# Projections: a shorter wait ahead of the queries' products, and VectorE's second parts in two pairs

## What was changed

`products_of(0, 2)`, the queries' products of chunk c, waits until VectorE has made the two second parts of the queries of chunk c-1 (r1 at 4c - 2), where it waited for all four (4c). The loop over second parts leaves `split` and becomes a step of its own, run for the two queries and then for the two keys. In B `combine_chunk` stands between the two pairs; in A nothing stands between them, so that VectorE's order there is as it was.

```diff
--- before.py
+++ after.py
@@ -381,19 +381,26 @@
                             last = nc.vector.tensor_tensor(vs[:, half, :, t, :, 0:HD], src[:, t],
                                                            bv[:, :].rearrange("p (g h d) -> p g h d", g=G, d=HD), ALU.add)
                     last.then_inc(s["v_ready"], 1)
-                    for m, (prod, rows, col) in enumerate(tensors):
-
-                        dve.wait_ge(s["q1"], M * c + (M if A and m > 1 else m + 1))
-                        first, second = parts[0:rows, m, 0, :].bitcast(F32), parts[0:rows, m, 1, :]
-                        if col is None:
-                            last = nc.vector.tensor_tensor(second, pR[prod][0:rows, :], first, ALU.subtract)
-                        else:
-                            last = nc.vector.scalar_tensor_tensor(out=second, in0=pR[prod][0:rows, :], scalar=bcol[0:rows, col:col + 1],
-                                                                  in1=first, op0=ALU.add, op1=ALU.subtract)
-                        last.then_inc(s["r1"], 1)
+
+                def second_parts(begin, past):
+                    def step(c, half, b):
+                        for m in range(begin, past):
+
+                            prod, rows, col = tensors[m]
+                            dve.wait_ge(s["q1"], M * c + (M if A and m > 1 else m + 1))
+                            first, second = parts[0:rows, m, 0, :].bitcast(F32), parts[0:rows, m, 1, :]
+                            if col is None:
+                                last = nc.vector.tensor_tensor(second, pR[prod][0:rows, :], first, ALU.subtract)
+                            else:
+                                last = nc.vector.scalar_tensor_tensor(out=second, in0=pR[prod][0:rows, :], scalar=bcol[0:rows, col:col + 1],
+                                                                      in1=first, op0=ALU.add, op1=ALU.subtract)
+                            last.then_inc(s["r1"], 1)
+                    return step
 
                 bias_columns(dve)
-                chunks(dve, [(1, norm), (0, split)] + ([] if A else [(2, combine_chunk)]), loop=A)
+
+                chunks(dve, [(1, norm), (0, split), (0, second_parts(0, 2))] + ([] if A else [(2, combine_chunk)])
+                       + [(0, second_parts(2, M))], loop=A)
 
             @block.scalar
             def _(act):
@@ -490,7 +497,8 @@
                 def products_of(first, past):
 
                     def step(c, half, b):
-                        wait(pe, s["r1"], M * c)
+
+                        wait(pe, s["r1"], M * c - (M - 2 if past == 2 else 0))
                         for k in range(first, past):
                             wT, at, rows = products[k]
                             for d in range(2):
```

## What the kernel has to compute

```python
x = x + attn_a(layernorm(x), ...)   # 16 heads, 4 groups of keys and values, relative positions
x = x + ffn(layernorm(x), ...)      # 32 experts, top 1, capacity 320
x = x + attn_b(layernorm(x), ...)   # 16 heads of keys and values, with biases
x = x + ffn(layernorm(x), ...)
# x: 8 x 1024 x 256, float32. Both attentions begin with the projections:
q, k, v = h @ Wq.T + bq, h @ Wk.T + bk, h @ Wv.T + bv    # h = layernorm(x); attn_a has no biases
```

## Baseline

| | us |
|---|---|
| Time, median of 3 runs (4719.28 to 4721.83) | 4719.45 |
| Profiled execution, its own time | 4735.39 |
| Span of its trace | 4733.7 |
| Projections A, first to last matmul, about | 38 to 198 |
| Projections B, first to last matmul, about | 2587 to 2782 |

### One profiled run, no edit

The page is one execution under the profiler, slowest core; times in us unless marked ns, Lnnn a source line. Parts: engine busy times, 40 slices in busy tenths (PEclk is TensorE's granted clock), DMA queues, the critical chain, the costliest instruction groups (busy, mean ns, idle before and its releaser), DMA issues. The chain is left out here.

```text
span 4733.7 us, 85687 instructions
## 1 busy us (share of the span) xinstructions
PE 4273.1 (90%) x30186; PEld 2259.5 (48%) x30186; DVE 3331.0 (70%) x7282; ACT 2962.5 (63%) x5602; POOL 1234.0 (26%) x1568
## 2 busy tenths in 40 slices
PE   7699999999999999978697978999999999975991
PEld 4355555555555555537465543333333333355661
DVE  5477777777777777737223669999999999945223
ACT  3257777777777777755112427888888888854110
POOL 0044444444444444416101321000000000025005
PEclk9889999999999999988798979999999999987996
DMA  6788888888888888836454862222222222233555
GB/s 186 215 275 268 266 270 272 266 270 264 272 271 269 268 267 266 268 110 209 142 181 131 296 191 50 67 70 71 63 68 70 64 66 69 52 133 115 168 179 153
DMA packets 597662, 846.56 MB, mean 179 GB/s; under 512 B 67895, under 2 KB 477487, under 8 KB 597272
## 3 DMA queue, kind: packets, MB, share of 16 engines
q1 hardware_dynamic: 582776, 805.84, 56.2%
q0 software_dynamic: 12288, 32.80, 2.3%
q10 hardware_dynamic: 2208, 2.90, 0.3%
HBM read 466.57 MB, written 375.41 MB: 178 GB/s over the span
## 5 line engine op out<-in xcount | busy, mean ns | idle before, releaser
L958 ACT ACTIVATE Aa_probs<-Aa_pE 128x512 f32<-128x512 f32 x2048 | 1120.3, 604 | 446.3 <-PE Aa_pE L776 400.9
L880 DVE TENSOR_REDUCE Ba_nm<-Ba_pM 128x1 f32<-128x1024 f32 x1024 | 1236.7, 1222 | 77.9 <-PE Ba_pM L799 70.4
L958 ACT ACTIVATE Ba_probs<-Ba_pE 128x512 f32<-128x512 f32 x2048 | 1112.4, 596 | 162.9 <-PE Ba_pE L753 44.6
L883 DVE TENSOR_REDUCE Aa_mpart<-Aa_pM 128x1 f32<-128x512 f32 x1024 | 704.8, 688 | 399.2 <-PE Aa_pM L811 388.3
L811 PE MATMUL Aa_pM<-attend_k,attend_q 62*128 62x512 f32 (+3 forms) x2688 | 839.6, 397 | 3.0 <-DVE Aa_mpart L890 1.5
L799 PE MATMUL Ba_pM<-attend_k,attend_q 62*128 62x512 f32 x2048 | 759.7, 452 | 23.1 <-DMA attend_q<-q_parts 19.6
L753 PE MATMUL Ba_pE<-attend_q,attend_k 64*128 64x512 f32 x2048 | 749.5, 445 | 0.0
L839 PE MATMUL Ba_pO<-Ba_probs,Ba_vals 128*32 128x256 f32 x8192 | 656.1, 392 | 40.4 <-ACT Ba_probs L958 40.4
L761 PE MATMUL Aa_pE<-attend_q,attend_k 64*128 64x512 f32 (+3 forms) x2048 | 648.8, 376 | 5.1 <-DMA attend_q<-maxima 3.7
L761 PEld LDWEIGHTS Aa_pE<-attend_q,attend_k 64*128 64x128 f32 x2048 | 336.4, 184 | 510.1 <-ACT Aa_probs L958 491.2
L839 PE MATMUL Aa_pO<-Aa_probs,Aa_vals 128*32 128x512 f32 x4096 | 546.3, 605 | 9.4 <-ACT Aa_probs L958 6.9
(11 more groups left out here) (243 smaller groups left out, 4781.7 us busy)
## 6 DMA issues: line engine op xcount, KB each, us to landing
Aa_bias<-relative_rows SPq DMA_DIRECT2D x512, 384.0 KB, 5.8
relative_rows<-Aa_relsb SPq DMA_DIRECT2D x512, 382.0 KB, 5.6
attend_q<-q_parts SPq DMA_DIRECT2D x768, 64.0 KB, 2.9
attend_k<-ka_parts SPq DMA_DIRECT2D x186, 128.0 KB, 5.9
attend_k<-kb_parts SPq DMA_DIRECT2D x186, 128.0 KB, 4.5
q_parts<-Ap_parts SPq DMA_DIRECT2D x32, 512.0 KB, 3.1
attended<-Aa_osb SPq DMA_DIRECT2D x64, 256.0 KB, 6.3
vb<-Bp_vs SPq DMA_DIRECT2D x32, 512.0 KB, 3.7
```

Source lines behind the costliest of these rows:

```text
L880: nc.vector.reduce_max(nm[:, u % 2, at:at + 1], both, AX.X, negate=True).then_inc(s["max_free"], 1)
L883: nc.vector.reduce_max(mpart[:, u % 2, at, 0:1], first, AX.X).then_inc(s["max_free"], 1)
L958: nc.scalar.activation(probs[:, g % 2, HEADS[n], :], pE[:, at_ring["s", g, n] % RING, :], ACT.Exp).then_inc(s["pe_free"], 1)
```

## A guess before measuring

TensorE's own work was taken to bound each chunk of projections B once its 1.07 us wait went: about 15 us over 15 or so chunks, 0 to 1 us in A; 4719.5 - 15 = 4704.5 us, between 4700 and 4712.5 us.

## Timing with the edit

The edit saved 0.53% of the run time.

The changed kernel takes 4696.69 us (median of 5 runs, 4691.49 to 4699.25), the kernel before 4721.83 us timed in turn with it (5 runs). The ratio is 0.9947, with a 95% interval from 0.9932 to 0.9961: faster by 25 us, of an interval from 18 to 32 us.

A forecast was written before the change was run, and what follows sets the result against it.

The forecast's parts named there:

- the mechanism named for projections B: Projections B: `combine_chunk` moves into VectorE's 1.60 us idle hole, the norm starts earlier, TensorE's 1.07 us wait goes; 15 to 16 us.
- projections A: Projections A: the 0.93 us wait of the queries' products only moves ahead of the transposes; 0 to 1 us gained.
- TensorE's own work of 12.48 - 1.07 = 11.41 us: Projections B: TensorE's work per chunk, above VectorE's chain of about 10.9 us, so TensorE sets the period.
- The feared limit: Projections B: stores no faster than DMA share 0.85, period near 12.0 us, gain about 6 us, 4713 us; within 0.2%: chance 0.17.

## Review

### Why the prediction was right or wrong

The kernel was forecast to go from 4719.5 to 4704.5 us, with a range from 4700 to 4712.5 us; it went to 4696.69 us, 25 us less than the 4721.83 us of the kernel before timed beside it, and not 15 us less. The direction and the mechanism named for projections B hold, and B gave most of it: 18 of the 25 us. The step that failed is projections A, put at 0 to 1 us, which gave about 7 us. B's 18 us alone would have left the time in the range: with the new order of VectorE alone, and the old wait, the kernel took 4704.84 us.

**Main cause, projections B: right, the size a little low.** The forecast was that TensorE waits 1.07 us in each chunk for normalized rows, that they come late because VectorE adds the experts' rows between the keys' second parts and the norm, and that this addition (1.66 us) fits into the hole ahead of the keys' second parts. With the new order alone the kernel took 4704.84 us in place of 4722.21 us, and projections B ran with TensorE busy 100 of 100 us (91.45 before), as in the changed kernel. The period, from one chunk's transposes to the next's, fell from 12.48 to 11.20 us; with the shorter wait alone it stayed at 12.48 us. The step that was mis-sized is "TensorE's own work of 12.48 - 1.07 = 11.41 us". The 1.07 us is the bracket of the transposes' row, idle time after the modelled end of the last matmul. In the row's own starts the queries' products lasted 2690.81 - 2686.14 = 4.67 us up to the transposes before, and 2671.30 - 2667.86 = 3.44 us after, 1.23 us less, since without the wait the next matmul starts ahead of the modelled end of the one before. The rows, one of before, then two of after:

```profile
2686.14 3.60 PE L497 MATMUL Bp_pR<-Bp_xT,wqTB 128*128 128x512 f32 x8
```

```profile
2667.86 3.60 PE L505 MATMUL Bp_pR<-Bp_xT,wqTB 128*128 128x512 f32 x8
2671.30 1.04 PE L484 MATMUL Bp_pT<-identF,Bp_xn 128*128 128x128 f32 x8
```

Another 0.06 us come from the transposes themselves. So a period gave 1.28 us, and 14 of them 18.0 us where 15 us were forecast.

**Projections A: wrong, and this put the time outside the range.** The forecast said that the 0.93 us of TensorE's idle time ahead of the queries' products "only move to the wait ahead of the transposes: 0 to 1 us gained". For a chunk at the full clock this is what happened: 9.73 us before and after, with the idle time now 1.36 us ahead of the transposes. But five chunks of the trace of before were not at the full clock. Behind the values' products and the idle time, the granted clock fell to 0.50 in the queries' products, they took 5.40 us in place of 3.70 us, held TensorE beyond the moment at which VectorE had the normalized rows ready (until 102.72 us, with the rows ready at 101.36 us, in one chunk), and so were on the path; each such period took 11.05 us. With the shorter wait alone no chunk behind the first was so, the clock was 1.00, and the kernel took 4713.07 us in place of 4722.21 us. With the old wait and VectorE's new order there were six such chunks. With the kernel before and the idle time filled by two useless matmuls there were none either, though the queries' products started later than ever, and the kernel took 4717.91 us. So the shorter wait gained its time, some 7 us in the traces, by moving TensorE's idle time and thereby holding the clock; only 0.9 us of it is an earlier start, in the last chunk. The hint stood in what was read: the window of A showed a granted clock of 0.93 beside the 1.00 of B, and of A's windows the forecast used the DMA share alone.

The Trainium skill, in "TensorE: Matmul & The Clock Gate", section "Part 1: The HAM clock gate (the "warmup" mystery)", says that a gate lets the array's clock through at half or at full rate, by how busy the array has lately been, and that the throttle events of the kernels measured there hold only these two. The traces agree as to the two levels: 0.50 and 1.00 in stretches of these stages. By which measure the idle time behind the values' products brings the fall, and the longer one ahead of the transposes doesn't, no run here settles.

**The feared limit: absent.** The forecast's way to next to no gain was that the stores could not be sent faster than at the DMA share of 0.85 read in A, so that B's period would end near 12.0 us, for a gain of about 6 us (by its own figures, 0.48 us in each of 15 chunks, it is 7 us). DMA went to 0.96 at 328 GB/s in B, and TensorE didn't wait for it. The forecast expected about 0.89, the share of 0.81 scaled with the period: the bytes per second did grow like that, from 295 to 328 GB/s or by 11%, but the busy share grew by 19%.

### What to carry to other kernels

Read the order of an engine's queue for work that is early or late by a whole stage: an addition of 1.66 us that stood between the last second part and the next norm cost TensorE 1.28 us per chunk, while VectorE sat idle for 1.60 us a little earlier in the same chunk. When a stage's granted clock is under 1.00, read several periods and not one: look for the slow ones, for what TensorE did before each, and count a moved idle time as a change of clock and not as nothing. The gain of a removed wait is best taken from start to start of the engine's rows; the bracket of idle time left out 0.21 of 1.28 us here, and the granted clock of a window said 1.00 for a first chunk in which matmuls started half as often as later.

### What the runs showed of the hardware

TensorE's clock fell from full to half rate in the midst of a stage that otherwise ran at full rate. With the old wait it fell in 5 and, in another trace, in 6 of the 15 chunks behind the first, always within the queries' products that follow 16 matmuls of 64 columns and 0.85 to 0.94 us of idle time, and was back at full rate before their end. The same stage with an idle time of 1.36 us ahead of the transposes, and none behind the values' products, kept the full clock in two traces, though its idle time is longer in sum (1.36 us a chunk against 0.93 + 0.22 us): the place of the idle time counted and not its sum. Why it did is open.

The 16 DMA engines went from 0.81 to 0.96 of their time, and from 295 to 328 GB/s, when the period of B fell by a tenth, and TensorE did not come to wait for them; with TensorE busy 100 of 100 us and the transfers at 0.96, the stage has little left on either.
